# A gated delta rule layer: the chunk inverse as a sum with one matmul product less, and a tail of 19 slots instead of 20

**Profile.** The page is one execution under the profiler, slowest core; times in us unless marked ns, Lnnn a source line. Parts: engine busy times, 40 slices in busy tenths (PEclk is TensorE's granted clock), DMA queues, the critical chain, the costliest instruction groups (busy, mean ns, idle before and its releaser), DMA issues.

```text
span 3394.8 us, 57303 instructions
## 1 busy us (share of the span) xinstructions
PE 3187.6 (94%) x18210; PEld 2528.4 (74%) x18210; DVE 2510.9 (74%) x5359; ACT 1984.0 (58%) x4832; POOL 1592.0 (47%) x2825
## 2 busy tenths in 40 slices
PE   0149999999999999999999999999999999999999
PEld 0138787878778877887787877787878778877865
DVE  7866777777777777777777777777777777777754
ACT  6735655565566655665566556655565556656652
POOL 7653545445454544445444544545354544545330
PEclk9989999999999999999999999999999999999999
DMA  3322222222222222222232222223222222223222
GB/s 112 124 79 88 84 59 85 81 71 69 81 88 78 78 71 83 71 83 66 84 87 79 60 84 78 81 59 91 82 84 62 82 82 72 80 69 89 71 55 75
DMA packets 296750, 267.79 MB, mean 79 GB/s; under 512 B 221664, under 2 KB 251488, under 8 KB 287200
## 3 DMA queue, kind: packets, MB, share of 16 engines
q1 hardware_dynamic: 287520, 134.09, 15.9%
q10 hardware_dynamic: 8928, 130.03, 10.5%
HBM read 233.35 MB, written 30.67 MB: 78 GB/s over the span
## 4 chain that ended last, share of the span: by engine, by line
PE 91%; DVE 1%; issue 1%; ACT 1%; POOLq 0%; POOL 0%; DVEq 0%; ACTq 0%
PE x L739 31%; PE lane L865 20%; PE x L830 7%; PE rb L759 5%; PE ra L747 4%; PE rc L772 3%; PE rb L830 3%; PE ra L830 3%; PE rc L770 2%; PE ra L748 2%; PE rc L789 2%; PE x L789 2%; PE rb L819 1%; PE x L780 1%; PE rc L796 1%; PE x L892 1%
## 5 line engine op out<-in xcount | busy, mean ns | idle before, releaser
L739 PE MATMUL x<-xs,w_high 128*128 128x512 f32 x3072 | 1056.9, 425 | 20.7 <-DVE attn L1317 7.7
L1020 ACT ACTIVATE uvec<-rb,cpos 128x128 f32<-128x128 f32 x512 | 160.4, 364 | 847.0 <-PE rb L759 847.0
L739 PE MATMUL x<-xs,w_low 128*128 128x512 f32 x1536 | 609.5, 397 | 0.0
L739 PEld LDWEIGHTS x<-xs,w_high 128*128 128x128 f32 x3072 | 526.8, 191 | 85.7 <-issue 12.4
L1124 ACT ACTIVATE slot<-lane 128x512 fp32r<-128x512 f32 x640 | 364.7, 650 | 154.2 <-PE lane L865 154.2
L1512 POOL TENSOR_TENSOR block_step<-block_in 64x14 f32<-64x14 f32 (+6 forms) x896 | 231.4, 258 | 341.3 <-DMA block_in<-blocks_dram 220.0
L739 PEld LDWEIGHTS x<-xs,w_low 128*128 128x128 f32 x1536 | 290.3, 189 | 67.2
L1488 POOL TENSOR_TENSOR lower<-bt,offdiag 128x512 fp32r<-128x512 f32 x128 | 163.3, 1276 | 366.1 <-DVE bt L1311 366.1
L1218 DVE SCALAR_TENSOR_TENSOR cacc<-x,cwv,cacc 128x511 f32<-128x511 f32 (+2 forms) x384 | 281.6, 747 | 37.9 <-ACT cacc L1007 3.3
L1569 POOL TENSOR_TENSOR rstd<-rarg,powers 128x8 f32<-128x8 f32 x64 | 107.0, 1672 | 416.3 <-DVE rarg L1255 416.3
L1218 DVE SCALAR_TENSOR_TENSOR cacc<-x,cwqk,cacc 128x511 f32<-128x511 f32 (+2 forms) x384 | 281.2, 746 | 28.0 <-ACT cacc L1007 6.1
(11 more groups left out here) (299 smaller groups left out, 7460.0 us busy)
## 6 DMA issues: line engine op xcount, KB each, us to landing
xs<-mix_dram ACTq DMA_DIRECT2D x62, 2048.0 KB, 7.7
gb<-cum_dram SPq DMA_DIRECT2D x128, 256.0 KB, 4.3
w_in<-in_w_qkvz SPq DMA_DIRECT2D x48, 512.0 KB, 4.1
w_out<-in_w_out SPq DMA_DIRECT2D x16, 512.0 KB, 5.8
blocks_dram<-bt SPq DMA_DIRECT2D x512, 8.0 KB, 1.5
inverse_dram<-block_out SPq DMA_DIRECT2D x64, 128.0 KB, 2.2
inv<-inverse_dram SPq DMA_DIRECT2D x512, 16.0 KB, 1.9
xacc<-in_x SPq DMA_DIRECT2D x4, 1024.0 KB, 10.1
```

The lines of the kernel that those rows point to most:

```text
L739: ins = mm(PROJ_BANK[kind][i][:, :], w, x, start=(k == 0 and j == 0), stop=(k == KC - 1 and j == 2))
L1020: ins = a(uvec[:, h, :], rb[:, sl(h, HD)], ACT.Copy, scale=sm2[p]["cpos"][:, ch, h:h + 1])
```

**Timings so far.**

- median of 3 runs: 3395.84 us (3394.86 to 3396.92)
- profiled execution, its own time: 3396.61 us
- span of the profile: 3394.8 us
- TensorE matmul busy: 3187.6 us (94%)
- VectorE busy: 2510.9 us (74%)
- ScalarE busy: 1984.0 us (58%)
- GpSimd busy: 1592.0 us (47%)
- chain that ended last, share of TensorE: 91%
- chain, the projections (line 739): 31%
- chain, the products of the inverse (line 865): 20%

**Computes.**

```python
def _chunk_gated_delta_rule(q, k, v, g, beta):          # CHUNK = 64
    q = _rmsnorm(q) * HD ** (-0.5); k = _rmsnorm(k) * HD ** (-0.5)
...
    g = jnp.cumsum(g.reshape(Bq, H, NC, CHUNK), axis=-1)
    decay = jnp.where(tril, jnp.exp(g[..., :, None] - g[..., None, :]), 0.0)
    M = jnp.where(stril, jnp.einsum('bhncd,bhnmd->bhncm', k_beta, k) * decay, 0.0)
    T = jax.scipy.linalg.solve_triangular(eye + M, jnp.broadcast_to(eye, M.shape), lower=True)
    v_c = jnp.einsum('bhnij,bhnjd->bhnid', T, v_beta)
    k_cumdecay = jnp.einsum('bhnij,bhnjd->bhnid', T, k_beta * jnp.exp(g)[..., None])
    def step(state, inp):
        q_i, k_i, v_i, g_i, dec_i, kcd_i = inp
        attn = jnp.einsum('bhcd,bhed->bhce', q_i, k_i) * dec_i
        v_new = v_i - jnp.einsum('bhcd,bhde->bhce', kcd_i, state)
        out_i = jnp.einsum('bhcd,bhde->bhce', q_i * jnp.exp(g_i)[..., None], state) + jnp.einsum('bhce,bhed->bhcd', attn, v_new)
        g_last = g_i[..., -1]
        state = state * jnp.exp(g_last)[..., None, None] + jnp.einsum('bhcd,bhce->bhde', k_i * jnp.exp(g_last[..., None] - g_i)[..., None], v_new)
        return (state, out_i)
...
```

**Patch.** The inverse is summed in another way. With X the product of the off-diagonal part and the inverse of the diagonal blocks, and P' = P + X P, the kernel before made X2, P' + X2 P' and then, with X4, the sum of that and X4 times it. The kernel after makes P' + X2 (P' + X2 (P' + X2 P')), without X4. That is ten products instead of eleven, six of them finished by additions on VectorE (before: five) and four by copies on ScalarE (before: six). The tail has ten slots instead of eleven. The second half of the second z projection moves from slot 11 to slot 10, the transposes of the heads from slot 10 to slot 11, and the eight half output products are spread anew. The heads are scaled by GpSimd behind its power instead of by VectorE. The sums of the keys and the small values made from them now stand in slot 10, ahead of the sums of the queries, as does the strictly masked copy of the key products. The exponentials of the decay start in slot 11 with one chunk.

```diff
--- before.py
+++ after.py
@@ -22,8 +22,8 @@
 ITERS = HQK * BATCH
 EPS = 1e-6
 BLK = 16
-SLOTS = 20
-JOBS = 11
+SLOTS = 19
+JOBS = 10
 FIRST = SLOTS - JOBS
 NB = P // BLK
 
@@ -507,7 +507,7 @@
         block_in = sb("block_in", [NB * HPG * NCH, BLK, BLK])
         block_step = sb("block_step", [NB * HPG * NCH, BLK, BLK])
         block_out = sb("block_out", [NB * HPG * NCH, 2, BLK, BLK], F32R)
-        kks = sq[:, 0, :].rearrange("p (c s) -> p c s", s=CH)
+        kks = sq[:, 1, :].rearrange("p (c s) -> p c s", s=CH)
         attn2 = [sb(f"attn{i}", [P, HPG, NCH, CH]) for i in range(2)]
         slot = [sb(f"slot{i}", [P, HPG, NCH, CH], F32R) for i in range(3)]
         pinv = sb("pinv", [P, HPG, NCH, CH], F32R)
@@ -557,7 +557,7 @@
                  "gathered block_in_loaded block_inverted block_stored inv16_loaded qtok_full squares_ready sk_ready exps_ready irk_ready ktok_full ktok_ready kk_full kq_products_full vtok_full "
                  "vtok_ready gneg_ready masked decay_ready b_ready lower_ready "
                  "kq_full w_ready oq_ready u_full u_ready os_full s_ready o_ready ss_ready rarg_ready "
-                 "rstd_ready h_ready ht_full ht_ready op_full op_ready attn_ready "
+                 "h_ready ht_full ht_ready op_full op_ready attn_ready "
                  "mix_loaded mix_clipped mix_exp_ready mix_products_ready mix_back_ready mix_scaled_ready mix_forward_ready mix_den_ready "
                  "mix_inverse_ready mix_out_ready mix_stored ffn_w_in ffn_abs_ready ffn_bw_ready ffn_turn_full ffn_turn_ready ffn_turn_stored "
                  "ffn_turn_in ffn_sig_ready ffn_base_ready ffn_full ffn_out_ready out_stored").split()
@@ -568,7 +568,7 @@
         added = [sem(f"head{h}_product_added") for h in range(HPG)]
 
 
-        ADDED = (4, 6, 7, 9, 10)
+        ADDED = (2, 4, 5, 6, 8, 9)
         block = c.enter_context(nc.Block())
 
         COL = {"qk": 0, "v": 256, "z": 512}
@@ -645,7 +645,7 @@
                 sp.wait_ge(S["block_stored"], m * 16 + 16)
                 if m > 0:
                     for h in range(HPG):
-                        await_product(sp, m - 1, h, 4)
+                        await_product(sp, m - 1, h, 2)
                 for a in range(NB):
                     rows = slice(a * BLK, (a + 1) * BLK)
                     sp.dma_start(inv16[rows, :, :, :, rows].rearrange("i h c w j -> i (h c w) j").bitcast(F32),
@@ -826,7 +826,7 @@
                     if m is not None:
                         W("z_ready", 2 * m + 2)
                 if (j, h) == (1, 0) and l is not None:
-                    W("sk_ready", l + 1)
+                    W("squares_ready", l + 1)
                 ins = mm(OUT_BANK[j][:, :], w_out[:, h, sl(j, P)], hT[:, h, :], start=(h == 0), stop=(h == HPG - 1))
                 if h == HPG - 1:
                     ins.then_inc(S["op_full"], 1)
@@ -837,12 +837,11 @@
             PRODUCTS = [
                 (lower, natural),
                 (natural, lower),
+                (s0, turned),
                 (s1, s0),
-                (s0, s1),
-                (s0, turned),
-                (lower, s2),
                 (s2, pinv),
-                (s0, pinv),
+                (s2, s0),
+                (s2, s1),
                 (pinv, None),
                 (None, s1),
                 (s2, pinv),
@@ -966,26 +965,25 @@
                         if L:
                             key_products(l, m, p)
                     elif k == 10:
+                        proj("z", 1, 2, 3)
                         if L:
                             query_tokens(l, m, p)
+                    elif k == 11:
                         if B:
                             heads_t(n, m)
-                    elif k == 11:
-                        proj("z", 1, 2, 3)
                     elif k == 12:
                         out(0, 0)
                     elif k == 13:
                         out(0, 1)
                     elif k == 14:
                         out(1, 0)
+                        out(1, 1)
                     elif k == 15:
-                        out(1, 1)
-                    elif k == 16:
                         out(2, 0)
                         out(2, 1)
+                    elif k == 16:
+                        out(3, 0)
                     elif k == 17:
-                        out(3, 0)
-                    elif k == 18:
                         out(3, 1)
 
             LOOP(pe, body)
@@ -1033,14 +1031,15 @@
                 W("qtok_full", l + 1)
                 a(sq[:, 0, :], x1[:, :], ACT.Square).then_inc(S["squares_ready"], 1)
 
-            def exp_decay(l, h):
+            def exp_decay(l, h, chunks):
                 W("gneg_ready", l + 1)
                 if l > 0:
                     W("attn_ready", 2 * l)
                 W("masked", 2 * l + h + 1)
-                for ch in range(NCH):
+                for ch in chunks:
                     ins = a(decay[:, h, ch, :], gb[:, h, sl(ch, CH)], ACT.Exp, bias=sm["gneg"][:, ch, h:h + 1])
-                ins.then_inc(S["decay_ready"], 1)
+                if NCH - 1 in chunks:
+                    ins.then_inc(S["decay_ready"], 1)
 
             def mix_exps(u, k, b):
                 W("mix_clipped", u + 1)
@@ -1146,12 +1145,13 @@
                             silu("qk", l, 0, qkT2[p][:, 1, :])
                         elif k == 8:
                             silu("qk", l, 1, qkT2[p][:, 0, :])
-                        elif k == 10:
+                        elif k == 11:
                             query_squares(l)
+                            exp_decay(l, 0, range(1))
                         elif k == 12:
-                            exp_decay(l, 0)
-                        elif k == 14:
-                            exp_decay(l, 1)
+                            exp_decay(l, 0, range(1, NCH))
+                            exp_decay(l, 1, range(NCH))
+                        elif k == 13:
                             exp_small(l, p)
                     if l == 0 and k == 16:
                         ffn_abs()
@@ -1171,7 +1171,7 @@
                             silu_z(m, 0, q)
                         elif k == 9:
                             copy_vtok(m)
-                        elif k == 11:
+                        elif k == 10:
                             silu_z(m, 1, q)
                             if L and 0 < l < ITERS - 1:
                                 load_input((b + 1) % BATCH)
@@ -1184,7 +1184,7 @@
                             mix_inverse(*mix_unit(l))
 
             s0, s1, s2 = slot
-            DEST = [s0, s1, s2, lower, pinv, s0, pinv, pinv, s1, s2, None]
+            DEST = {0: s0, 1: s1, 3: s2, 7: s1}
             LOOP(act, body)
             ffn_sigmoid(3, 0)
             ffn_sigmoid(3, 1)
@@ -1262,18 +1262,22 @@
                 v.tensor_tensor(work, x0[:, :].rearrange("p (c s) -> p c s", s=CH), ident[:, :].unsqueeze(1).to_broadcast([P, NCH, CH]), ALU.mult)
                 dve.drain()
                 v.tensor_reduce(sums[:, 0, :], work, AX.X, ALU.add)
-
-            def query_sums(l):
+                dve.drain()
+                v.tensor_tensor(kks, x0[:, :].rearrange("p (c s) -> p c s", s=CH),
+                                t["strict"][:, :].unsqueeze(1).to_broadcast([P, NCH, CH]), ALU.mult)
+
+            def query_sums(l, p):
 
                 W("squares_ready", l + 1)
                 v.tensor_reduce(sums[:, 1, :], sq[:, 0, :].rearrange("p (c s) -> p c s", s=CH), AX.X, ALU.add)
+                dve.drain()
+                v.tensor_scalar(qe[p][:, :], sums[:, 1, :], HD * EPS, HD * EPS * HD * EPS, ALU.mult, ALU.add)
 
             def small(m, p):
 
                 dve.drain()
                 W("masked", 2 * m + 2)
                 v.tensor_scalar(skt[:, :], sums[:, 0, :], HD * EPS, None, ALU.add)
-                v.tensor_scalar(qe[p][:, :], sums[:, 1, :], HD * EPS, HD * EPS * HD * EPS, ALU.mult, ALU.add)
                 v.tensor_tensor(sm["edd"][:, :, :], glast[:, :, :],
                                 sm["gct"][:, :, :], ALU.subtract).then_inc(S["sk_ready"], 1)
                 g, b = m // BATCH, m % BATCH
@@ -1286,11 +1290,6 @@
                 dve.drain()
                 v.tensor_scalar(sm["cneg"][:, :, :], sm2[p]["cpos"][:, :, :], -1.0, None, ALU.mult)
                 dve.drain()
-
-            def heads(n):
-                W("rstd_ready", n + 1)
-                o = oraw[:, :, :, :].rearrange("p c h e -> p (c h) e")
-                v.tensor_tensor(o, o, sm["rstd"][:, :, :].rearrange("p c h -> p (c h)").unsqueeze(2).to_broadcast([P, NCH * HPG, HD]), ALU.mult).then_inc(S["h_ready"], 1)
 
             def gate_heads(n, p, hs=((0, ra), (1, rb))):
                 for h, bank in hs:
@@ -1301,11 +1300,6 @@
 
             def b_matrix(l, h, p):
 
-                if h == 0:
-                    W("kk_full", l + 1)
-                    v.tensor_tensor(kks, x0[:, :].rearrange("p (c s) -> p c s", s=CH),
```

(33 more changed lines are left out.)

**Predicted.** The prediction took TensorE alone, without a gap, to bound the kernel's 48.51 us iteration. 54 us saved minus 29 and 3 us of holes gave 22 us less, 3374 us; predicted 3372 us, range 3345 to 3392.

**After the run.** The kernel now needs 1.1% more time.

The kernel after takes 3432.98 us (3431.14 to 3440.44, four runs), the kernel before beside it 3395.41 us (four runs): ratio 1.0114, 95% interval 1.0102 to 1.0126, so it is 37.6 us slower. The profiled execution has a span of 3433.1 us.

The account below looks back on a forecast made before the run.

Parts of the forecast that it names:

- the product less: On TensorE's queue: one of eleven products per iteration, 8 matmuls, taken away; 0.84 us, over 64 iterations 54 us saved.
- GpSimd is no limit: GpSimd ahead of the heads' transposes: scaling 1,024 columns takes an estimated 2.6 us, done by 1611.6; transposes start near 1615.9.
- a little more where the scans of VectorE run beside GpSimd: In two of four iterations, VectorE's scans beside GpSimd may lose a little more; no size given.
- Its way to the slower side: VectorE enters product 2 late; its backlog stops TensorE over 1 us an iteration, about 3408 us; chance of slower 0.08.
- the hole ahead of the output product: TensorE waits for VectorE's additions and gatings ahead of the first half output product: about 0.45 us, 29 us in all.
- later slots: Slots after the first half output product, with more additions on VectorE: fit to about 0.05 us, 3 us in all.

**Why the prediction was wrong, and which of its steps held.**

The prediction was 3372 us with a range of 3345 to 3392; its sum, 54 us saved by the product less and 32 us given back, gave 3374. The kernel took 3433 us, 37.6 us more than the one before.

**The main cause.** Of four iterations, which share their weights, GpSimd splits weights for v in the first and for qk in the fourth; VectorE runs two scans in the second and the third. The change made GpSimd's queue 1.9 us longer ahead of these splits, by the scaling of the heads, and moved VectorE's small `tensor_scalar` on the key sums forward: in a fourth iteration it starts 5.5 us behind the start of product 0, the first of the inverse, before it was 7.9, and the splits now end at 7.3, before at 6.0. Together they put that operation into the time of the split, where it took 1.81 instead of 0.17 us, and with it the addition of product 2, the gating and the output product came late on TensorE. In the iterations with a split neither does this alone, as the runs below show. With only GpSimd's splits moved behind its next operation, no work removed, the kernel took 3380.1 us, 53 us less. With only the small values moved back behind the query sums it took 3380.8 us. With the scaling alone put into the kernel before, that took 3394.3 us beside 3395.4. With the scaling given back to VectorE in the kernel after, and the small values left forward, the iterations with a split took 47.6 us, the shortest of all; that kernel took 3400.4 us, since VectorE's longer queue cost 0.7 to 1.0 us in each iteration with scans. Four different edits that pull the two apart, or never bring them together, agree on the iterations with a split.

**Where the 53 us come from.** These are the 53 us between the kernel after and the one with only the splits moved. A part is waiting, and a part is the clock. Over the span the granted clock is 0.984 in the first and 0.992 in the second. Span times what is missing to 1 gives 55 and 27 us, so by this estimate about 28 of the 53 us were lost by TensorE running at its lower level of 1.2 GHz behind the waits; the rest, about 25 us, is waiting. The lengths of the iterations give the same: an iteration with a split takes 48.6 us where the clock stayed up, 0.9 more than with the splits moved, and 50.3 or more in the 16 of 30 where it fell. In the iteration shown above the clock was 0.50 for some 3 us, the half output product behind the wait took 1.94 instead of 1.10 us and the next product 1.60 instead of 0.84. The Trainium skill's page "TensorE: Matmul & The Clock Gate", section "What's actually happening", says that the clock has only a half and a full level and follows how busy TensorE has been. By that rule a wait can cost more than its length; the rows agree, 0.50 and 1.00, with 0.76 and 0.53 only in stretches of 1 us that hold a change. Why the clock fell behind the same two waits in 16 iterations and not in the other 14 stays open, and the lower level was not taken away by itself in any run.

**The step that failed: what GpSimd may do to VectorE.** The prediction said that GpSimd is no limit, since its scaling is done some 4 us ahead of the transposes. That was true of the scaling, which took 1.90 us, less than the estimated 2.6; no transpose of the heads shows a wait for it. But it looked at GpSimd only as a producer. It did not ask what stands behind the scaling on GpSimd (4.3 us of splits in two iterations of four) and which VectorE operations would run beside it. The kernel before already had the sign: VectorE's scaling there took 1.23 us, and 2.91 where it met a split, whose own second half took 3.18 instead of 2.39 us. The prediction named "a little more where the scans of VectorE run beside GpSimd", so it knew of the effect, but looked for it in the wrong iterations and put no price on it: 53 us were missing from the sum. Its way to the slower side, VectorE late at product 2 by its backlog, named the place and 3408 us, but gave it 8 in 100 and had neither the cause nor the clock.

**The step that held: the product.** Predicted were 8 matmuls less per iteration, 0.84 us, 54 us in all. In iterations at the full clock TensorE is busy for about 47.2 us against 48.05 before.

**The step that held, a size somewhat off: the hole ahead of the output product.** Predicted were 0.45 us ahead of the first output product, because VectorE has two additions and two gatings between product 2 and it, and 0.05 us in later slots: 32 us in all. The hole measured 0.55 us where VectorE is in time and 0.70 where it is late. With the small values moved back the idle time of TensorE is 0.62 us per iteration, 40 us over 64 iterations. The same sum with this size, 54 - 40, gives 3381 us: the two kernels without the collision on the key sums measured 3380.1 and 3380.8. So the sum of 3374 us would have stood but for the collision, 6 us off.

**The scans.** The prediction expected a little more loss where scans run beside GpSimd. In two iterations of four VectorE's second scan runs beside GpSimd's scaling and takes 2.85 instead of 1.2 us. That changed little: with the splits moved away these iterations take 48.0 and 47.8 us, and with the small values moved back, which gives VectorE time, 47.9 both.

**What was expected of a repair and did not come.** With the second z half and the transposes of the heads back in their old slots and the splits moved as well, the hole was to vanish and the kernel to reach 3342 us. It took 3400.4 us. In the iterations with scans the hole stayed at 0.63 to 0.70 us. In those with a split it was gone (under 0.1 us in nearly all, before 0.55), but there the splits came later and met the operation for the query sums (1.66 us) and those of the B matrix (2.25 instead of 1.13 us), and TensorE waited behind these. How the whole 54 us could be had was not shown by any run.

**What to carry to other kernels.**

When work moves to GpSimd, follow the whole queue behind it and lay it beside VectorE's queue: what counts is not only whether the moved result is in time, but which `tensor_scalar` or two-input operation now falls into a long GpSimd instruction. A tiny operation whose time equals the rest of another engine's instruction is the sign of it, and the cure is an order, not less work. Where iterations differ by period, make the sum for each kind of them: here the loss lay in two of four.

**What was not expected of the hardware.**

- A `tensor_scalar` on 4 columns took up to 2.1 us instead of 0.17 beside GpSimd, and ended with GpSimd's instruction. A scan of 512 columns took 2.85 us instead of 1.2, four operations of 128 columns with two inputs in SBUF 2.25 us instead of 1.13. Three operations of 512 columns that read at most one tile of SBUF kept their 0.69 us beside a split.
- Behind two waits of TensorE close together, 0.55 to 0.90 and 0.70 us, its clock fell to 0.50, for some 3 us or twice that, in 12 of 15 fourth and 4 of 15 first iterations; in the others with the same waits it stayed at 1.00. With a single wait of 0.55 to 0.70 us at this place it stayed at 1.00 in every iteration from the third on.
